# Routed expert layers: where PE and DVE read which expert owns a block

## The chip, the cores and the metric

The kernel runs on one core of a Trainium2 chip. The metric is the device time of one execution in microseconds (us). The core has five engines with a program each: TensorE (PE), VectorE (DVE), ScalarE (ACT), GpSimd (POOL) and SyncE (SP). They meet only at semaphores. PE's array and the weight loads that go ahead of its matmuls are shown apart, as PE and PEld. The sequencer of an engine, which takes the instructions in order, waits at semaphores and does the work on registers itself, is shown with a q behind the engine's name (PEldq, DVEq).

## What is computed

Eight sequences of 371 rows of 128 features go through four layers, each an attention block and a mixture of experts, all in float32. The change is in the experts. Of the first layer the reference has, cut to the core:

```python
gate_probs = jax.nn.softmax(xf @ gate_w + gate_b, -1)
w, idx = jax.lax.top_k(gate_probs, 2)
w = w / jnp.sum(w, axis=-1, keepdims=True)
cw = jnp.sum(jax.nn.one_hot(idx, 16) * w[..., None], axis=1)
he = jnp.einsum('nd,edh->enh', xf, expert_w1) + expert_b1[:, None, :]
te = swiglu5(he, ...)        # clip, g*sigmoid(alpha*g)*(u+shift)
oe = jnp.einsum('enh,ehd->end', te, expert_w2) + expert_b2[:, None, :]
y = jnp.einsum('ne,end->nd', cw, oe)
```

The four expert layers differ: L0F has 16 experts and a shared one, width 96, swiglu5; L1F 8 experts, width 512, relu, with biases; L2F 8 experts, width 512, silu gate, no biases; L3F 8 experts and a shared one, width 256, silu gate, no biases.

## The kernel before

`routed_experts` (line 691) computes a layer for the chosen experts alone. The tokens come in two groups of 12 tiles. For each group the router's choice is turned into a place for every token and choice, the tokens are scattered by expert to a DRAM buffer (POOL, line 1202), and the buffer is cut into blocks of 128 rows. Each block belongs to one expert, its **owner**. DVE writes the owners as integers to `owners` once the routing is done; who owns a block is known only at run time. There are 39 blocks a group in L0F and 31 in the others, so 78 and 62 a layer.

`ITEMS` is the list that the engines work through: 12 token tiles for the shared expert (where there is one), the blocks of both groups, and 12 more tiles for the shared expert. The loop over the items is unrolled when the program is built. `owner_of` (line 784) reads one owner from SBUF to a register of the engine that calls it; it becomes a TENSOR_LOAD, a register operation and a check of the range. The register then gives the address of the owner's weights or biases in SBUF, through `of`. PE needs it in every routed layer, DVE only where there are biases (L0F, L1F), ACT only in L0F, for the factor in its tanh.

For step i, with a lead of 2 items in L0F and 1 elsewhere, PE's program is:

1. `turn_block` (line 823): transpose the rows of block i+LEAD+1. It waits at line 820 until ACT has copied the block before.
2. `owner_of` for item i+LEAD (line 784).
3. `project` (line 840 in L0F, 843 elsewhere): the block times its owner's first weights, into `hid_bank`. It waits at line 833 for ACT's copy of the block.
4. `turn_hidden` (line 851): transpose item i's hidden rows. It waits at line 849 for ACT's copy of the item before, and for DVE to have finished the hidden rows.
5. `output` (line 864): the item before, times its owner's second weights. The register is used a second time here.

DVE's program for step i in L0F is: `owner_of` for item i+2, `hidden` (line 1075, adds the bias), `glue` for i+1 (line 1089), `clip` for i+2 (line 1083, uses the same register), `gate` for i+1 (line 1095). In L1F it is `owner_of`, `hidden` (line 1071) and `evict` (line 1107). L2F and L3F have no read on DVE; its `hidden` is line 1066. In the second half of the blocks a `combine` (lines 1121 and 1123) stands at the end of every third step of L0F and every second of the others, twelve times: it waits for a tile of the first group to be gathered back (POOL, line 1212) and adds it to the residual. The twelve combines of the second group follow the loop.

ACT copies the turned blocks (line 908), the turned hidden rows (line 936) and in L0F the outputs (line 916), and computes the tanh in L0F (line 929), for which it reads the owner itself.

An instruction whose semaphore isn't there yet holds the sequencer of its engine and all that follows it.

Of the kernel before, what the change touches and what calls it, by code (L numbers as in the profile page):

```python
# [32 lines left out]
GT = GB * T3  # L33
# [657 lines left out]
def routed_experts(k, pos, layer):  # L691
# [3 lines left out]
    kind, E, R, FT, PJ, bias = g["kind"], g["routed"], g["rows"], g["tiles"], g["proj"], g["bias"]  # L695
# [68 lines left out]
    n = len(ITEMS)  # L764
    first = len(owned)
    blocks = 2 * NB
    LEAD = 2 if swiglu else 1
# [5 lines left out]
    def is_block(i):  # L773
        return ITEMS[i][0] == "block"
# [4 lines left out]
    def hid_bank(i, p=0):  # L779
        return 1 + i % 4 if swiglu else 1 + 2 * (i % 2) + p  # L780

    def owner_of(eng, i):
        c = ITEMS[i][1]
        return eng.value_load(owners[0:1, c // NB, c % NB:c % NB + 1], min_val=0, max_val=E - 1)

    def of(arr, e):
        return arr[:, bass.ds(e, 1)] if not isinstance(e, int) else arr[:, e:e + 1]

    def pe(eng):
# [35 lines left out]
        def project(i, e):  # L825
            if i >= (4 if swiglu else 2):
                if swiglu:
                    eng.wait_ge(biased, i - 3)
                else:
                    eng.wait_ge(h1_ready, i - 1)  # L830
            if is_block(i):
                c = ITEMS[i][1]
                eng.wait_ge(xs_ready, c + 1)
                x = xsT[:, c % 3, :]
            else:
                b, t = divmod(ITEMS[i][1], T3)
                x = xT[:, b, t * P:(t + 1) * P]
            w = of(w1, e).rearrange("p a f -> p (a f)")
            if swiglu:
                m = eng.matmul(ps[:, hid_bank(i), 0:PJ * F], x, w, start=True, stop=True)  # L840
            else:
                for p in range(PJ):
                    m = eng.matmul(ps[:, hid_bank(i, p), 0:F], x, w[:, p * F:(p + 1) * F], start=True, stop=True)  # L843
            m.then_inc(hid, 1)
# [35 lines left out]
        experts_of = {}  # L880
        for i in range(-LEAD - 1, n + 1):
            if 0 <= i + LEAD + 1 < n and is_block(i + LEAD + 1):
                turn_block(ITEMS[i + LEAD + 1][1])
            if 0 <= i + LEAD < n:
                experts_of[i + LEAD] = owner_of(eng, i + LEAD) if is_block(i + LEAD) else E
                project(i + LEAD, experts_of[i + LEAD])
            if 0 <= i < n:
                turn_hidden(i)
            if 0 <= i - 1 < n:
                output(i - 1, experts_of.pop(i - 1))  # L890
# [78 lines left out]
    def dve(eng):  # L969
# [91 lines left out]
        def hidden(i, e):  # L1061
            if silu:
                eng.wait_ge(half, i + 1)
                if i >= 2:
                    eng.wait_ge(h_turned, i - 1)
                eng.tensor_tensor(h1[:, i % 2, :], gated[:, i % 2, :], ps[:, hid_bank(i, 1), 0:F], ALU.mult).then_inc(h1_ready, 1)  # L1066
            elif relu:
                eng.wait_ge(hid, i + 1)
                if i >= 2:
                    eng.wait_ge(h_turned, i - 1)  # L1070
                eng.tensor_tensor(h1[:, i % 2, :], ps[:, hid_bank(i), 0:F],
                                  of(b1.rearrange("p (e f) -> p e f", e=N), e).rearrange("p a f -> p (a f)"), ALU.add).then_inc(h1_ready, 1)
            else:
                eng.wait_ge(hid, i + 1)
                eng.tensor_tensor(hb[:, i % 2, :], ps[:, hid_bank(i), 0:PJ * F],
                                  of(b1.rearrange("p (e f) -> p e f", e=N), e).rearrange("p a f -> p (a f)"), ALU.add).then_inc(biased, 1)
# [9 lines left out]
        def glue(i):  # L1086
            eng.wait_ge(tanhed, i + 1)
            eng.wait_ge(clipped, 2 * i + 2)
            eng.scalar_tensor_tensor(sg[:, i % 2, :], th[:, i % 2, :], 1.0, gc[:, i % 2, :], ALU.add, ALU.mult).then_inc(glued, 1)
# [76 lines left out]
            eng.wait_ge(limits, 8)  # L1166
        eng.sem_inc(set_up, 1)
        eng.wait_ge(assigned, 2)
        experts_of, waiting = {}, list(range(2 * GT))
        for i in range(-LEAD, n + 1):  # L1170
            if 0 <= i + LEAD < n:
                j = i + LEAD
                experts_of[j] = E if not is_block(j) else owner_of(eng, j) if bias else 0
                hidden(j, experts_of[j])
            if swiglu and 0 <= i + 1 < n:
                glue(i + 1)
            if swiglu and 0 <= i + LEAD < n:
                clip(i + LEAD, experts_of.pop(i + LEAD))
            if swiglu and 0 <= i + 1 < n:
                gate(i + 1)  # L1180
            if 0 <= i - 1 < n and not (swiglu and is_block(i - 1)):
                evict(i - 1, experts_of.pop(i - 1, E))
            gone = i - first - NB - 8
            if waiting[0] < GT and gone >= 0 and gone % (3 if swiglu else 2) == 0 and waiting[0] < gone // (3 if swiglu else 2) + 1:
                combine(waiting.pop(0))
# [1436 lines left out]
```

## Time and profile before

| | us |
|---|---|
| median of 3 runs | 2811.44 |
| lowest and highest | 2808.69, 2817.70 |
| the profiled execution, its own time | 2816.16 |
| its span, first to last instruction | 2814.6 |

| engine | busy us | share of the span | instructions |
|---|---|---|---|
| PE, matmuls | 2155.3 | 77% | 24308 |
| PE, weight loads | 1629.2 | 58% | 24308 |
| DVE | 1349.4 | 48% | 4126 |
| ACT | 919.6 | 33% | 2268 |
| POOL | 655.9 | 23% | 647 |

The profile is of one execution. Register operations and waits don't count as busy; they are found under their line, with the q engines. A matmul in float32 is done as two passes, each with a weight load, so one `project` of L0F counts as two instructions. The granted clock (PEclk) is the share of 2.4 GHz that TensorE was given: 1.0 is 2.4 GHz and 0.5 is 1.2 GHz, and a number between is a mix over time. In the chain and in the waits "issue" is time in which an engine waited for nothing that the profile shows. The block loops of the four expert layers lie at about 1189 to 1347 (L0F), 1549 to 1690 (L1F), 2265 to 2456 (L2F) and 2654 to 2762 us (L3F).

### The profile page before, as it was taken

What the parts mean: (1) busy time and instruction counts of PE and PEld (TensorE: products, weight loads), DVE (VectorE), ACT (ScalarE), POOL (GpSimd) and SP (SyncE); (2) the same over time, 40 slices, a digit from 0 to 9 for tenths busy, and PEclk for the clock granted to TensorE, in tenths of its full rate; (3) what the DMA queues carried; (4) which work ended last, traced back from release to release, by engine and by line L of the source; (5) the groups of instructions that cost most, each with busy time, mean ns of one, the idle gap of its engine ahead of it and who ended that gap; (6) DMA issues with size and microseconds to landing.
All of it is one profiled execution on the core that took longest, in us unless ns stands there. A gap on an engine that the chain in (4) does not pass through costs nothing.

```text
span 2814.6 us, 67114 instructions
## 1 busy us (share of the span) xinstructions
PE 2155.3 (77%) x24308; PEld 1629.2 (58%) x24308; DVE 1349.4 (48%) x4126; ACT 919.6 (33%) x2268; POOL 655.9 (23%) x647
## 2 busy tenths in 40 slices
PE   4888888888888885688373991889889489926795
PEld 2777777777777774555253771444444356614785
DVE  4556466556556464666564353332332423425444
ACT  3333433434333432255230330322322034413252
POOL 1112112112112121523324333000000341241634
PEclk6899999999999997666585995999999589968798
DMA  8000000000000001223130222000000021100232
GB/s 253 2 2 3 4 2 4 2 3 3 3 3 3 3 2 52 78 74 83 34 127 29 75 74 79 0 1 0 0 0 0 16 66 51 48 25 1 60 97 70
DMA packets 115710, 101.00 MB, mean 36 GB/s; under 512 B 15113, under 2 KB 106401, under 8 KB 114145
## 3 DMA queue, kind: packets, MB, share of 16 engines
q1 hardware_dynamic: 99010, 72.19, 8.4%
q0 software_dynamic: 16384, 24.47, 3.1%
q8 instruction: 214, 3.51, 0.5%
q14 instruction: 102, 0.84, 0.1%
HBM read 55.29 MB, written 41.20 MB: 34 GB/s over the span
## 4 chain that ended last, share of the span: by engine, by line
PE 48%; issue 22%; DVE 10%; POOL 9%; ACT 3%; DMA 2%; POOLq 1%; DVEq 1%; ACTq 0%; SPq 0%
PE psum L843 8%; PE psum L864 6%; PE psum L1714 5%; PE psum L1694 4%; PE psum L2045 4%; POOL routed_x L1202 3%; PE psum L851 3%; PE psum L1948 3%; PE psum L1723 2%; POOL scratch L1212 2%; PE psum L840 2%; POOL scratch L2428 1%; PE psum L823 1%; POOLq L136 1%; DMA scratch<-routed_y,scratch 1%
## 5 line engine op out<-in xcount | busy, mean ns | idle before, releaser
L1948 PE MATMUL psum<-w_l 64*64 64x64 f32 (+1 forms) x13824 | 495.5, 225 | 74.4 <-DVE w_l L2382 29.1
L1948 PEld LDWEIGHTS psum<-w_l 64*64 64x64 f32 x13824 | 458.6, 137 | 122.8 <-issue 103.6
L1212 POOL DMA_INDIRECT scratch<-routed_y,scratch x192 | 197.9, 1031 | 469.4 <-DMA routed_y<-scratch 308.2
L843 PE MATMUL psum<-w_l,scratch 128*128 x620 | 252.8, 523 | 0.8 <-ACT scratch L908 0.6
L864 PE MATMUL psum<-w_l,scratch 128*128 (+3 forms) x1540 | 246.2, 292 | 0.0
L1202 POOL DMA_INDIRECT routed_x<-scratch x192 | 201.3, 1048 | 150.6 <-DVE scratch L1042 93.3
L864 PEld LDWEIGHTS psum<-w_l,scratch 128*128 128x128 f32 (+1 forms) x1540 | 212.6, 204 | 7.5 <-ACT scratch L936 0.4
L1066 DVE TENSOR_TENSOR scratch<-scratch,psum 128x256 f32<-128x256 f32 (+1 forms) x148 | 78.8, 533 | 240.0 <-ACT scratch L923 240.0
L2215 ACT COPY w_l<-psum 128x512 f32<-128x512 f32 (+1 forms) x240 | 130.0, 542 | 182.2 <-PE psum L1948 181.8
L2045 PE MATMUL psum<-scratch 128*128 128x128 f32 x768 | 123.8, 338 | 58.6 <-issue 24.2
L851 PEld LDWEIGHTS psum<-ident,scratch 128*128 128x128 f32 (+1 forms) x770 | 102.7, 144 | 106.6 <-issue 62.9
L1767 ACT ACTIVATE scratch<-psum 128x742 f32<-128x742 f32 (+1 forms) x96 | 75.7, 788 | 269.2 <-PE psum L1714 269.2
L851 PE MATMUL psum<-ident,scratch 128*128 128x128 f32 (+1 forms) x770 | 148.5, 290 | 10.8 <-DVE scratch L1095 9.7
L2045 PEld LDWEIGHTS psum<-scratch 128*128 128x128 f32 x768 | 120.6, 251 | 60.3 <-issue 60.3
L216 POOL TENSOR_TENSOR ln_rs<-ln_ve,neghalf 128x3 f32<-128x3 f32 x34 | 29.0, 854 | 495.8 <-DVE ln_ve L212 495.8
L1714 PE MATMUL psum<-scratch 128*128 128x371 f32 (+1 forms) x384 | 142.9, 498 | 0.0
L1694 PE MATMUL psum<-scratch 128*128 128x371 f32 x384 | 130.6, 501 | 15.4 <-ACT scratch L1754 14.6
L233 PE MATMUL psum<-ident,xn 128*128 128x128 f32 x102 | 19.2, 302 | 159.0 <-DVE xn L223 153.2
L2421 POOL TENSOR_TENSOR scratch<-scratch,w_l 128x512 f32<-128x512 f32 x25 | 26.3, 1052 | 491.7 <-DVE scratch L2262 491.7
L843 PEld LDWEIGHTS psum<-w_l,scratch 128*128 128x128 f32 x620 | 104.8, 193 | 40.9 <-issue 34.8
L823 PE MATMUL psum<-ident,scratch 128*128 128x128 f32 x264 | 82.2, 311 | 57.1 <-DMA scratch<-routed_x 56.1
L923 ACT ACTIVATE scratch<-psum 128x256 f32<-128x256 f32 (+1 forms) x148 | 70.2, 475 | 166.5 <-PE psum L843 166.5
(318 smaller groups left out, 3896.7 us busy)
## 6 DMA issues: line engine op xcount, KB each, us to landing
scratch<-routed_x SPq DMA_DIRECT2D x60, 256.0 KB, 3.2
routed_y<-scratch SPq DMA_DIRECT2D x60, 256.0 KB, 2.4
routed_x<-zeros SPq DMA_DIRECT2D x1, 4992.0 KB, 21.1
routed_y<-zeros SPq DMA_DIRECT2D x1, 4992.0 KB, 38.1
w_l<-in_l1f_w SPq DMA_DIRECT2D x2, 2048.0 KB, 13.6
w_l<-in_l2f_w SPq DMA_DIRECT2D x1, 4096.0 KB, 17.9
routed_x<-scratch POOLq DMA_INDIRECT x192, 2.3
scratch<-routed_y,scratch POOLq DMA_INDIRECT x192, 2.5
```

What stands on the lines that cost most here:

```text
L823: eng.transpose(ps[:, 0, 0:P], xs[:, ld % XSLOTS, c % NB % 4, :], k.ident[:]).then_inc(xs_turned, 1)
L843: m = eng.matmul(ps[:, hid_bank(i, p), 0:F], x, w[:, p * F:(p + 1) * F], start=True, stop=True)
L851: m = eng.transpose(ps[0:R, 5, f * P:(f + 1) * P], h1[:, i % 2, f * R:(f + 1) * R], k.ident[:])
L864: m = eng.matmul(ps[:, 6 + i % 2, 0:D], hT[:, i % 2, f, :], of(w2, e)[:, :, f, :].rearrange("p a d -> p (a d)"), start=f == 0, stop=f == F ...
L1066: eng.tensor_tensor(h1[:, i % 2, :], gated[:, i % 2, :], ps[:, hid_bank(i, 1), 0:F], ALU.mult).then_inc(h1_ready, 1)
L1202: eng.indirect_dma_start(k.xs_dram, bass.IndirectOffsetOnAxis(at[0:r, gr, t, c:c + 1], 0), xn[0:r, gr, t, :], None).then_inc(k.scattered[g ...
L1212: eng.indirect_dma_start(got[0:r, slot, c, :], None, k.y_dram, bass.IndirectOffsetOnAxis(at[0:r, gr, t % GT, c:c + 1], 0)).then_inc(k.gath ...
L1694: m = eng.matmul(ps[:, j, 0:L], q[:, half, g, t * P:(t + 1) * P], kT[:, 1 - half, 4 * g + j, 0:L], start=True, stop=True)
L1714: m = eng.matmul(ps[0:ROWS[t], j, 0:L], kT[:, 1 - half, 4 * g + j, t * P:t * P + ROWS[t]], qm[:, g, 0:L], start=True, stop=True)
L1948: m = eng.matmul(out(p)[h], lhsT(p)[h], rhs(p)[h], start=start, stop=stop)
L2045: i = eng.matmul(wide(bank)[:, p, :], both[:, x, p, :], diagonals[:, x, p, :], start=True, stop=True)
L2215: eng.copy(XX[:, x, j:], squares(x)[:, j:]).then_inc(xt_copied, 1)
```

## The change

PE reads the owner of the next item behind the product of this one: the read for item i+LEAD+1 follows `project(i+LEAD)` and stands ahead of `turn_hidden(i)`. DVE reads the owner of the next item as the last thing but `combine` in its step, and that of the first item ahead of the loop. `hidden`, `project` and all others take the register that was read one step before. ACT's reads stay where they are. Nothing that is computed and no wait changes.

```diff
@@ PE, the loop over the items @@
             if 0 <= i + LEAD + 1 < n and is_block(i + LEAD + 1):
                 turn_block(ITEMS[i + LEAD + 1][1])
             if 0 <= i + LEAD < n:
-                experts_of[i + LEAD] = owner_of(eng, i + LEAD) if is_block(i + LEAD) else E
                 project(i + LEAD, experts_of[i + LEAD])
+            if 0 <= i + LEAD + 1 < n:
+                experts_of[i + LEAD + 1] = owner_of(eng, i + LEAD + 1) if is_block(i + LEAD + 1) else E
             if 0 <= i < n:
                 turn_hidden(i)
@@ DVE, the loop over the items @@
-        experts_of, waiting = {}, list(range(2 * GT))
+        experts_of, waiting = {0: E if not is_block(0) else owner_of(eng, 0) if bias else 0}, list(range(2 * GT))
         for i in range(-LEAD, n + 1):
             if 0 <= i + LEAD < n:
-                j = i + LEAD
-                experts_of[j] = E if not is_block(j) else owner_of(eng, j) if bias else 0
-                hidden(j, experts_of[j])
+                hidden(i + LEAD, experts_of[i + LEAD])
...
             if 0 <= i - 1 < n and not (swiglu and is_block(i - 1)):
                 evict(i - 1, experts_of.pop(i - 1, E))
+            if 0 <= i + LEAD + 1 < n:
+                experts_of[i + LEAD + 1] = E if not is_block(i + LEAD + 1) else owner_of(eng, i + LEAD + 1) if bias else 0
             gone = i - first - NB - 8
             if waiting[0] < GT and gone >= 0 and gone % (3 if swiglu else 2) == 0 and waiting[0] < gone // (3 if swiglu else 2) + 1:
                 combine(waiting.pop(0))
```

PE in the middle of L0F's blocks, before. TENSOR_LOAD and the two ISA rows behind it are one read of an owner; an ISA row of line 840 or 864 sets the address from the register.

```order
L823 MATMUL psum<-ident,scratch 128x128 [waits l0f_xsT_ready,l0f_xs_landed3]
L784 TENSOR_LOAD scratch
L784 ISA x2
L840 ISA [waits l0f_xsT_ready,l0f_biased]
L840 MATMUL psum<-w_l,scratch 128x192
L851 MATMUL psum<-ident,scratch 96x128 [waits l0f_hT_ready,l0f_h1_ready]
L864 ISA [waits l0f_block_out,l0f_hT_ready]
L864 MATMUL psum<-w_l,scratch 128x128
```

The same place of PE's program after the change.

```order
L823 MATMUL psum<-ident,scratch 128x128 [waits l0f_xsT_ready,l0f_xs_landed3]
L840 ISA [waits l0f_xsT_ready,l0f_biased]
L840 MATMUL psum<-w_l,scratch 128x192
L784 TENSOR_LOAD scratch
L784 ISA x2
L851 MATMUL psum<-ident,scratch 96x128 [waits l0f_hT_ready,l0f_h1_ready]
L864 ISA [waits l0f_block_out,l0f_hT_ready]
L864 MATMUL psum<-w_l,scratch 128x128
```

The read has gone from between the block's transpose (line 823) and its product (line 840) to between that product and the transpose of the hidden rows (line 851). It is so in each block of all four layers, with line 843 for 840 in the three others.

DVE in L0F, at an item with a combine (`gathered1` is one of four slots for gathered rows), before.

```order
L1095 TENSOR_TENSOR scratch<-scratch 128x96 [waits l0f_h_turned,l0f_glued]
L1121 SCALAR_TENSOR_TENSOR scratch<-scratch,h 128x128 [waits gathered1]
L1123 SCALAR_TENSOR_TENSOR h<-scratch 128x128 [waits l0f_combined]
L784 TENSOR_LOAD scratch
L784 ISA x2
L1075 ISA [waits l0f_hidden]
L1075 TENSOR_TENSOR scratch<-psum,w_l 128x192
```

And after; its lines are one further down here.

```order
L1096 TENSOR_TENSOR scratch<-scratch 128x96 [waits l0f_h_turned,l0f_glued]
L784 TENSOR_LOAD scratch
L784 ISA x2
L1122 SCALAR_TENSOR_TENSOR scratch<-scratch,h 128x128 [waits gathered1]
L1124 SCALAR_TENSOR_TENSOR h<-scratch 128x128 [waits l0f_combined]
L1076 ISA [waits l0f_hidden]
L1076 TENSOR_TENSOR scratch<-psum,w_l 128x192
```

The read has moved from behind the combine to ahead of it. In an item without a combine there is nothing between `gate` and the next read, and DVE's order is what it was.

## Rows read from the trace of the kernel before

**Rows 1.** busy time in the four block loops; (x) counts instructions.

```profile
core 0: us, PE busy (x) PEld busy (x) DVE busy (x) ACT busy (x) POOL busy (x), PEclk, DMA share, GB/s
1190.00:1346.00 156.00, 133.94 (x459) 89.50 (x460) 102.86 (x405) 79.27 (x303) 44.91 (x44) 0.61 0.28 77
1550.00:1690.00 140.00, 139.93 (x882) 105.85 (x883) 64.12 (x138) 51.12 (x120) 44.40 (x43) 0.98 0.25 70
2265.00:2450.00 185.00, 184.14 (x970) 123.98 (x970) 61.73 (x132) 78.78 (x176) 45.31 (x44) 0.99 0.20 55
2655.00:2762.00 107.00, 106.94 (x672) 93.05 (x671) 44.11 (x142) 55.77 (x183) 44.97 (x44) 0.98 0.34 94
```

**Rows 2.** the chain that ended last within L0F's loop, shares by line.

```profile
by line: PE psum L840 33.7%; PE psum L864 16.4%; issue 16.4%; PE psum L851 9.1%; PE psum L823 7.2%; DVE scratch L1083 5.1%; DVEq L784 2.7%; DVE scratch L1089 2.5%; DVE scratch L1095 1.6%; DVE scratch L1075 1.4%; DVE h L1123 1.4%; DVE scratc
```

**Rows 3.** waits of that loop: us in total, times, longest.

```profile
PEld psum L840 <- issue: 45.0, 76, 1.2
...
DVE scratch L1075 <- PE psum L840: 36.8, 64, 1.3
...
PE psum L840 <- issue: 14.1, 38, 0.8
PEld psum L851 <- DVE scratch L1095: 13.8, 35, 1.0
```

**Rows 4.** reads (line 784) in L0F: ns min/median/max, first and last start.

```profile
L784 PEldq TENSOR_LOAD <-scratch x78: 297/306/632, 1189.3 to 1345.8; - x78
L784 DVEq TENSOR_LOAD <-scratch x78: 298/305/779, 1189.8 to 1348.0; - x78
```

**Rows 5.** one read by PE and its next step, at 1233 us.

```profile
L784 PEldq TENSOR_LOAD <-scratch x1: 302/302/302, 1233.1 to 1233.1; - x1
...
L833 PEldq EVENT_SEMAPHORE  x1: 51/51/51, 1233.8 to 1233.8; - x1
```

**Rows 6.** timeline of PE's weight loads in L0F: start, us, what, idle before.

```profile
1231.72 0.50 PEld L840 LDWEIGHTS psum<-w_l,scratch 128*128 128x128 f32 x2 [0.27 <-issue]
1232.56 0.16 PEld L851 LDWEIGHTS psum<-ident,scratch 128*96 128x96 f32 x1 [0.34 <-DVE scratch L1095]
...
1233.99 0.50 PEld L840 LDWEIGHTS psum<-w_l,scratch 128*128 128x128 f32 x2 [0.62 <-issue]
```

**Rows 7.** timeline of PE's matmuls in the same stretch.

```profile
1233.36 0.42 PE L823 MATMUL psum<-ident,scratch 128*128 128x128 f32 x1
1234.00 1.00 PE L840 MATMUL psum<-w_l,scratch 128*128 x2 [0.22 <-issue]
1234.80 0.42 PE L851 MATMUL psum<-ident,scratch 128*96 128x128 f32 x1
1235.01 0.42 PE L864 MATMUL psum<-w_l,scratch 97*128 x1
```

**Rows 8.** timeline of DVE in the same stretch.

```profile
1233.17 0.36 DVE L1075 TENSOR_TENSOR scratch<-psum,w_l 128x192 f32<-128x192 f32 x1 [0.67 <-PE psum L840]
...
1234.27 0.25 DVE L1095 TENSOR_TENSOR scratch<-scratch 128x96 f32<-128x96 f32 x1
1235.16 0.36 DVE L1075 TENSOR_TENSOR scratch<-psum,w_l 128x192 f32<-128x192 f32 x1 [0.64 <-PE psum L840]
```

**Rows 9.** the owner reads in L3F.

```profile
L784 PEldq TENSOR_LOAD <-scratch x62: 297/301/404, 2654.9 to 2762.2; - x62
```

**Rows 10.** pieces of the chain in L3F: start, us, what.

```profile
2700.98 0.87 PE psum L843 x4
...
2702.62 0.99 PE psum L843 x4
```

**Rows 11.** pieces of the chain in L0F, round a combine.

```profile
1302.39 0.30 DVEq L784
...
1303.02 0.07 DVEq L1075
```

**Rows 12.** busy time in 20 us of L0F, columns as in rows 1.

```profile
1270.00:1290.00 20.00, 15.48 (x66) 10.02 (x66) 13.30 (x53) 11.42 (x44) 8.61 (x9) 0.83 0.34 95
```

## Prediction

> **What bounds the kernel now.** I read the stretches of the four expert layers' block loops first [rows 1]. In the second and third layer (L1F, L2F) TensorE is busy in 139.93 of 140 us and 184.14 of 185 us at a granted clock of 0.98 and 0.99. In the fourth (L3F) it is busy too, 106.94 of 107 us. In the first (L0F) it is not: 133.94 of 156 us, at a clock of 0.61, so mostly at 1.2 GHz. Whatever this change gives has to come from L0F, and a little from L3F.
>
> Next, the chain that ended last within L0F's loop [rows 2]: line 840, the product of a block with its owner's first weights, has 33.7% of 156 us, "issue" has 16.4% (25.6 us), and DVE's own reads of an owner 2.7% (4.2 us). "Issue" means that nothing the profile shows held the engine. The waits say where [rows 3]: the weight load of line 840 had 45.0 us of it before it, in 76 pieces for 77 blocks, and the matmuls of line 840 still 14.1 us. DVE waits 36.8 us for line 840, and the transposes of line 851 wait 13.8 us for DVE's gate (line 1095).
>
> What stands ahead of line 840 in PE's program is the register read of line 784. Its load alone takes a median 0.31 us on PE and on DVE [rows 4], and it is followed by a register operation and a range check. For one block: the load begins at 1233.1 and the next step of PE's program (line 833) at 1233.8 [rows 5], so the whole read holds PE's sequencer some 0.65 us. In that time it hands nothing to the array. The array shows it [rows 6, 7]: line 823's transpose starts at 1233.36, line 840 at 1234.00, 0.64 us later, with the weight load idle for 0.62 us. When nothing waits, as between lines 851 and 864 (1234.80 and 1235.01), starts are 0.21 us apart, though each lasts 0.42. So line 840 stood 0.43 us late.
>
> **PE in L0F: the read goes behind line 840.** The same three instructions now follow a product that is already queued, which takes 1.00 us [rows 7]. What is queued behind the read there is line 851 with its waits, then line 864 and line 823. In half of the items line 851 is waiting for DVE anyway (1232.56, idle 0.34 [rows 6]), which is later than line 840's 1231.72 + 0.65; there the read costs nothing. In the others line 851 needs only to be queued before line 840's second pass is through, and the 0.65 us read just about fits under 1.00 us. If that cover were gone, up to 0.65 us would come back.
>
> What is late next is a loop that takes in two items, since DVE works on item i+2's product before it gates item i+1. Line 840 start to DVE's line 1075: 1234.00 to 1235.16, 1.16 us. Line 1075 to the end of line 1095: 1233.17 to 1234.27 + 0.25, 1.35 us. Then 0.05 us to line 851, and from line 851's weight load at 1232.56 to line 840 at 1234.00, 1.44 us [rows 6 to 8]. That is 4.00 us for two items, 2.00 for one; the loads of all blocks give (1345.8 - 1189.3) / 77 = 2.03 [rows 4], so this loop explains the pace. With line 840 starting 0.43 us sooner the loop takes 3.57, 1.79 an item: 0.21 us less. Twelve of the 77 items also carry a combine; for the 65 others I take 65 x 0.21 = **13.7 us**. Bounds: nothing, if another loop of the same length stands behind (ACT reads the owner too, ahead of its tanh, and is not changed); and all of DVE's wait for line 840, 36.8 us, since once that is gone DVE is the bound.
>
> A rule of the Trainium skill speaks against this gain ("Advanced Engine Details and Errata", Sequencer Loop): other engine instructions can be read and queued while a control instruction runs. By it the read would cost L0F nothing already and the term would be 0; rows 5 to 7 show that here nothing for the array is queued during a read, because the queue had run empty. The same skill gives a register load a floor of some 600 ns ("DMA: Bandwidth & Descriptors", Latency and other measured facts). The trace has half of that for the load and about that for the whole read; by 600 ns for the load alone the read would be near 0.95 us and hardly fit under line 840.
>
> **PE in L1F and L2F.** The same read is there in each block, and the array has no gap to close [rows 1]: the sequencer is ahead of it. Moving the read removes nothing. It costs nothing either, since per block the sequencer does the same steps and the array's queue stays filled. The very first block of each of the two layers has its read between the first transpose and the first product, with nothing in flight: at most 0.65 us each; together **1 us**, between 0 and 1.3.
>
> **PE in L3F.** One block takes (2762.2 - 2654.9) / 61 = 1.76 us [rows 9]; the array needs some 1.65, as from 2700.98 to 2702.62, and in the next block the four passes of line 843 take 0.99 instead of 0.87 [rows 10]. That is PE's sequencer being just late with line 843, behind the same read. All of it is 0.11 x 61 = 6.7 us. But the sequencer is nearly full here wherever the read stands: its work for one block is unchanged. I take **3 us**; bounds -6 (lines 851 and 864 become late by as much as line 843 was, 0.1 us a block) and +6.7.
>
> **DVE.** Its loop was: read, line 1075, ..., line 1095, combine. It is: line 1075, ..., line 1095, read, combine. In items without a combine the order is word for word the same, so nothing changes. In the twelve items with a combine (lines 1121 and 1123, tiles of the first group; L1F has twelve too) the read used to start only when the combine was through: 1302.39, 0.30 us for the load, and line 1075's first step at 1303.02, 0.63 us later, on the chain [rows 11]. Now it runs while line 1095 is waiting or working, and the combine starts perhaps 0.3 us later for it. At best the 4.2 us that DVE's reads have on the chain [rows 2] come back, and the read can also be late under the combine: I take **3 us**, bounds 0 and 4.2. In L1F TensorE is the bound and DVE has time: nothing.
>
> **Sum.** 13.7 + 1 + 3 + 3 = 20.7 us. No transfer, no queue of SP or POOL and no wait value is moved; the stores and gathers behind a layer start as much sooner as its blocks end, so the gain goes through. The profiled execution took 2816.2 us around a span of 2814.6: 2795.5. The median of the three runs is 2811.4, and 4.7 lower than the profiled one: 2790.7, so **2791 us**.
>
> **Rivals.**
> (a) The order takes the gain back: the read ahead of line 851 holds lines 864 and 823 and the copies that ACT makes of them, and ACT's own read and tanh set the same pace as now. For it: ACT's loop passes PE's read at either place. Against: line 840 lies in DVE's loop, which explains 2.00 of 2.03. Left over: the 1 us, and 3 us here or there: 2803 to 2811, say 2807, no change.
> (b) Slower: line 840's cover is too short. In the half of the items where line 851 does not wait for DVE (39 of 77), it becomes late by 0.65 + 0.10 (its own steps) - 0.50 (line 840's two weight loads, [rows 6]) = 0.25 us, and the loop through ACT passes that on: 10 us in L0F, with 6 us in L3F, 16 us against no gain: 2827. It decides from the point where a read takes longer than the array has work queued at line 840.
> (c) The clock. Between 1270 and 1290, at a granted clock of 0.83, the array did 66 matmuls in 20 us against 459 in 156 us (58.8 in 20) in the whole loop [rows 1, 12]. At six matmuls a block that is 1.82 us. If the closed gaps let L0F run at 2.4 GHz throughout, an item gains about 0.2 us more, 77 x 0.2 = 15 us: 2776. The Trainium skill has this as a rule ("TensorE: Matmul & The Clock Gate", What's actually happening): the slow clock is the default and a busy array is released from it. Against: the array is counted busy in 86% of the loop already, and is still mostly held.
> (d) The change does nothing because the read has moved only in name: for PE the instructions as built rule it out, since the read stands behind line 840 in every block; for DVE it is so in all items but the twelve of a layer that carry a combine.
>
> **Chances.** Forecast 0.58 (2780 to 2802), (a) 0.22, (b) 0.08, (c) 0.12. A difference of under 0.3% (8.4 us, 2803 to 2820) is about what a measurement of this kernel cannot tell from none. Faster: 0.58 + 0.12 + a share of (a) that ends just under 2803: 0.71; within 0.3%: 0.21; slower: 0.08. The range leaves out (b) above and the far end of (c) below: 2774 to 2811.
>
> **What would show it.** In L0F's loop the weight load of line 840 should have lost most of its 45.0 us of "issue", DVE's wait for line 840 should fall from 36.8 to some 20 us, the period from 2.03 to 1.82 or so, and the wait of line 851 for DVE should grow. Between reads and line 1075 in items with a combine, DVE's read should leave the chain. L1F and L2F should keep their time, with TensorE busy throughout, and a block of L3F should take 1.66 to 1.74 us. I am wrong if "issue" only moves from line 840 to line 851, or if ACT's line 929 takes DVE's place as the last wait.

## The result, and the profile after

The change takes 2798.3 us, the median of four runs (2797.69 to 2799.24), against 2814.4 of the four runs of before that were made with it: a ratio of 0.9945, 95% interval 0.9926 to 0.9965. It is 16.1 us faster. The forecast was 20.7 us and 2791 us, with a range of 2774 to 2811.

The profiled span fell from 2814.6 to 2797.7 us. For the four block loops I read when the first and the last block are transposed (line 823), in both traces. This is line 823 after the change, in the four layers (count, ns min/median/max, first and last start):

```profile
L823 PE MATMUL psum<-ident,scratch x78: 274/299/448, 1188.5 to 1327.9; 128*128 128x128 f32 x78
...
L823 PE MATMUL psum<-ident,scratch x62: 272/273/446, 1531.0 to 1669.7; 128*128 128x128 f32 x62
...
L823 PE MATMUL psum<-ident,scratch x62: 272/273/448, 2248.0 to 2438.1; 128*128 128x128 f32 x62
...
L823 PE MATMUL psum<-ident,scratch x62: 272/273/421, 2637.1 to 2744.5; 128*128 128x128 f32 x62
```

| from the first to the last block, us | before | after |
|---|---|---|
| L0F | 156.2 | 139.4 |
| L1F | 140.9 | 138.6 |
| L2F | 190.9 | 190.1 |
| L3F | 107.3 | 107.5 |

L0F gives 16.8 us, with 2 us more in the few items that follow its last block. L1F gives 2.2, L2F 0.8, L3F nothing. That is more than the span shows, since the stages between differ from run to run: from the last block of L1F to the first of L2F it is 575.3 us before and 578.3 after. It is 575.2 in experiment e3, which has the reads of L1F as the change has them, and 578.3 in e2, which has PE's where they were before, so this does not belong to the change. For this reason the experiments below are compared by their loops first.

The same two stretches as in [rows 1] for L0F and L3F, and the chain in L0F's loop, to be held against [rows 2] (its lines are one higher after the change, but for PE's):

```profile
core 0: us, PE busy (x) PEld busy (x) DVE busy (x) ACT busy (x) POOL busy (x), PEclk, DMA share, GB/s
1190.00:1328.00 138.00, 111.39 (x459) 73.33 (x458) 102.67 (x402) 77.26 (x301) 44.72 (x44) 0.83 0.31 88
2638.00:2745.00 107.00, 106.61 (x671) 91.03 (x670) 45.36 (x142) 57.12 (x183) 44.91 (x44) 0.98 0.34 94
...
by line: issue 27.2%; DVE scratch L1084 21.2%; DVE scratch L1090 10.1%; DVEq L784 7.5%; DVE scratch L1096 5.9%; PE psum L840 5.4%; PE psum L864 5.0%; PE psum L851 3.2%; DVEq L1076 2.7%; DVE scratch L1076 2.7%; DVE scratch L1122 2.4%; DVEq L
```

Before, the chain in L0F was PE: line 840 alone had 33.7% of it. After, line 840 has 5.4%, and the chain is DVE: its clips (L1084), its glue (L1090), its gate (L1096) and its own read (DVEq L784, 7.5%). The granted clock of the stretch rose from 0.61 to 0.83. The waits, against [rows 3]:

```profile
PEld psum L851 <- DVE scratch L1096: 51.3, 76, 1.5
...
DVE scratch L1076 <- issue: 18.0, 53, 0.7
...
DVE scratch L1076 <- PE psum L840: 6.1, 14, 0.8
...
PEld psum L840 <- issue: 1.3, 7, 0.3
```

The weight load of line 840 had 45.0 us of "issue" ahead of it and has 1.3; that in front of its matmuls, 14.1 us, is below 0.2. DVE's wait for line 840 went from 36.8 to 6.1 us. Line 851 waits 51.3 us for DVE's gate where it waited 13.8. Ahead of DVE's own line 1076 (1075 before) there are now 18.0 us of "issue". DVE's timeline, with what it waited for at the end of a line, shows what that is:

```profile
1228.55 0.36 DVE L1076 TENSOR_TENSOR scratch<-psum,w_l 128x192 f32<-128x192 f32 x1 [0.67 <-PE psum L840]
1228.82 0.25 DVE L1090 SCALAR_TENSOR_TENSOR scratch<-scratch 128x96 f32<-128x96 f32 x1
1229.16 0.57 DVE L1084 TENSOR_SCALAR scratch<-scratch 128x96 f32<-128x96 f32 x2
1229.65 0.25 DVE L1096 TENSOR_TENSOR scratch<-scratch 128x96 f32<-128x96 f32 x1
1230.21 0.36 DVE L1076 TENSOR_TENSOR scratch<-psum,w_l 128x192 f32<-128x192 f32 x1 [0.31 <-issue]
```

From 1228.55 to 1230.21, 1.66 us, DVE waits for no one: 1.35 us of work, then 0.31 us in which its sequencer is still at the read. I found no turn with a read in it that is shorter by more than 0.01 us, and half of the blocks have a period of under 1.74 us. The mean over 77 is (1327.9 - 1188.5) / 77 = 1.81 us (2.03 before).

### The profile page after: what moved, and what is told of

Same layout as the page of the kernel before. It is cut to its first block, busy times and chain, and to the rows that moved or that the text cites. A ratio compares the mean times of both kernels' runs of the same rounds, so it can differ in the third digit from the quotient of the medians.

```text
span 2797.7 us, 67114 instructions
## 1 busy us (share of the span) xinstructions
PE 2131.2 (76%) x24308; PEld 1609.2 (58%) x24308; DVE 1350.6 (48%) x4126; ACT 919.2 (33%) x2268; POOL 656.8 (23%) x647
## 4 chain that ended last, share of the span: by engine, by line
PE 45%; issue 23%; DVE 11%; POOL 9%; ACT 3%; DMA 2%; POOLq 1%; DVEq 1%; ACTq 0%; SPq 0%
PE psum L843 8%; PE psum L864 5%; PE psum L1715 5%; PE psum L1695 4%; PE psum L2046 4%; POOL routed_x L1203 4%; PE psum L1949 3%; PE psum L851 3%; PE psum L1724 2%; POOL scratch L1213 2%; POOL scratch L2429 1%; DVE scratch L1084 1%; POOLq L136 1%; PE psum L823 1%; ACT scratch L1755 1%
## 5 line engine op out<-in xcount | busy, mean ns | idle before, releaser
L864 PEld LDWEIGHTS psum<-w_l,scratch 128*128 128x128 f32 (+1 forms) x1540 | 203.0, 197 | 8.9 <-ACT scratch L937 0.4
L1695 PE MATMUL psum<-scratch 128*128 128x371 f32 x384 | 131.8, 505 | 14.1 <-ACT scratch L1755 13.3
## 6 DMA issues: line engine op xcount, KB each, us to landing
w_l<-in_l1f_w SPq DMA_DIRECT2D x2, 2048.0 KB, 13.5
```

What stands on the lines that cost most here:

```text
L864: m = eng.matmul(ps[:, 6 + i % 2, 0:D], hT[:, i % 2, f, :], of(w2, e)[:, :, f, :].rearrange("p a d -> p (a d)"), start=f == 0, stop=f == F ...
L1695: m = eng.matmul(ps[:, j, 0:L], q[:, half, g, t * P:(t + 1) * P], kT[:, 1 - half, 4 * g + j, 0:L], start=True, stop=True)
```

## Experiments

Loops in us, from the first to the last line 823. Ratios are to runs of the kernel before made beside them; where there is one run, there is no ratio.

| kernel | median us | ratio, 95% interval | L0F | L1F | L2F | L3F |
|---|---|---|---|---|---|---|
| before | | | 156.2 | 140.9 | 190.9 | 107.3 |
| the change | 2798.3 | 0.9945 (0.9926 to 0.9965) | 139.4 | 138.6 | 190.1 | 107.5 |
| e1_pe_only | 2796.8 | 0.9919 (0.9899 to 0.9939) | 141.0 | 139.2 | 190.1 | 106.0 |
| e2_dve_only | 2815.6 | 0.9997 (0.9985 to 1.0008) | 154.6 | 139.5 | 190.7 | 107.2 |
| e3_pe_not_l3f | 2790.8 | 0.9915 (0.9886 to 0.9945) | 138.0 | 138.8 | 190.0 | 105.8 |
| e4_sp_later | 2790.4 | 0.9906 (0.9886 to 0.9927) | 137.8 | 138.9 | 190.0 | 103.1 |
| e5_warm | 2803.9 | 0.9956 (0.9939 to 0.9972) | 147.0 | 140.8 | 190.8 | 107.2 |
| e6_twice_new | 2869.1 | | 165.3 | 149.8 | 191.5 | 143.7 |
| e7_act_evict | 2794.3 | 0.9918 (0.9891 to 0.9945) | 138.8 | 138.3 | 191.0 | 106.2 |
| e8_dve_mid | 2806.4 | 0.9969 (0.9953 to 0.9985) | 148.6 | 138.8 | 190.1 | 107.3 |
| e9_warm_after | 2792.2 | 0.9925 (0.9909 to 0.9942) | 137.6 | 138.4 | 190.1 | 107.0 |
| e10_no_read_pe | 2786.7 | | 137.7 | 138.8 | 190.1 | 100.1 |
| e11_no_read_dve | 2776.4 | | 125.9 | 138.8 | 190.1 | 106.0 |
| e12_best | 2789.6 | 0.9902 (0.9886 to 0.9919) | 137.6 | 138.2 | 191.1 | 101.8 |

The same code in L0F gives 139.4, 138.0 and 137.8 us (the change, e3, e4), and in L3F 107.5, 106.0 and 106.0 (the change, e1, e11). A difference between two loops of under 2 us says nothing here.

### Which half of the change gives the time

e1 moves PE's reads alone:

```diff
             if 0 <= i + LEAD < n:
-                experts_of[i + LEAD] = owner_of(eng, i + LEAD) if is_block(i + LEAD) else E
                 project(i + LEAD, experts_of[i + LEAD])
+            if 0 <= i + LEAD + 1 < n:
+                experts_of[i + LEAD + 1] = owner_of(eng, i + LEAD + 1) if is_block(i + LEAD + 1) else E
```

> PE's reads moved as in the change, DVE's left where they were. Theory: PE's read ahead of line 840 was the cost, so this keeps 13 to 15 of the 16 us: about 2800 us, and L0F's loop (first to last line 823) takes 141 to 143 us, against 156.2 before and 139.4 with the whole change. Rival: the gain is mostly the twelve combines that no longer hold DVE's read; then this gives 4 us at most, 2810 us.

e2 moves DVE's alone; its PE is that of before.

```diff
-        experts_of, waiting = {}, list(range(2 * GT))
+        experts_of, waiting = {0: E if not is_block(0) else owner_of(eng, 0) if bias else 0}, list(range(2 * GT))
...
+            if 0 <= i + LEAD + 1 < n:
+                experts_of[i + LEAD + 1] = E if not is_block(i + LEAD + 1) else owner_of(eng, i + LEAD + 1) if bias else 0
             gone = i - first - NB - 8
```

> DVE's reads moved as in the change, PE's left ahead of line 840. Theory: 2 to 4 us faster than before, 2808 to 2811 us, since twelve reads of 0.63 us leave the chain and PE's loop remains; L0F's loop 152 to 154 us. Rival (the combines are the gain): 12 us or more, 2800 us.

PE's half takes L0F's loop from 156.2 to 141.0 us, DVE's from 156.2 to 154.6, and together it is 139.4: 15.2 and 1.6 make 16.8. The rival, that the combines held the time, is out: e2 as a whole can't be told from before. The part of DVE is within what two runs of one loop differ by, so it is 1.6 us or nothing. The whole times say the same: e1's ratio (0.9919) is not above the change's (0.9945).

In L1F each half by itself takes 1.4 to 1.7 us and both take 2.2. e5 below, with both reads in their old place, has 140.8 there as before has, and all runs with either moved, but for the two reads a block of e6, have 138.2 to 139.5. The gain is small, but it can be located. Line 823 of the first six blocks and the busy time of the stretches behind it, before:

```profile
L823 PE MATMUL psum<-ident,scratch x6: 272/421/447, 1548.4 to 1560.0; 128*128 128x128 f32 x6
...
1548.00:1560.00 12.00, 10.82 (x42) 6.62 (x43) 3.06 (x5) 3.01 (x8) 9.26 (x10) 0.67 0.36 107
1560.00:1690.00 130.00, 130.00 (x845) 99.59 (x843) 61.07 (x133) 48.58 (x113) 36.69 (x36) 1.00 0.25 70
```

And after the change:

```profile
L823 PE MATMUL psum<-ident,scratch x6: 272/345/446, 1531.0 to 1540.9; 128*128 128x128 f32 x6
...
1531.00:1541.00 10.00, 9.53 (x43) 5.83 (x44) 3.06 (x5) 3.01 (x8) 7.69 (x8) 0.76 0.36 109
1541.00:1670.00 129.00, 129.00 (x843) 99.41 (x842) 61.13 (x133) 48.30 (x113) 37.85 (x37) 1.00 0.26 71
```

The first five periods take 11.55 us before and 9.84 after, 10.3 with PE's half alone (e1) and 10.7 with DVE's (e2). Nearly all the others are 2.30 us in both, at a granted clock of 1.00; together they differ by 0.5 us. So 1.7 of the 2.2 us come from the start of the loop, where the array isn't full yet and runs in part at 1.2 GHz. The 0.8 us of L2F lie wholly in its first four periods, 10.8 us before and 10.0 after; the 56 behind the fifth take 176.9 us in every run.

### How much of it is the clock

The granted clock in L0F rose with the change. To raise it without moving a read, e5 gives the kernel before two more transposes a block, into the bank that line 840 then overwrites, ahead of the read, where the array idles:

```diff
             if 0 <= i + LEAD < n:
+                if swiglu and is_block(i + LEAD) and i + LEAD >= 4:
+                    eng.wait_ge(biased, i + LEAD - 3)
+                    for _ in range(2):
+                        eng.transpose(ps[:, hid_bank(i + LEAD), 0:P], k.tri[:], k.ident[:])
                 experts_of[i + LEAD] = owner_of(eng, i + LEAD) if is_block(i + LEAD) else E
                 project(i + LEAD, experts_of[i + LEAD])
```

> The kernel before, with its reads where they were, and in each block of L0F two more 128-column transposes ahead of the read, in the time in which the array idles before line 840 (their result is overwritten by line 840). The granted clock of L0F's loop was 0.61 before and 0.83 after the change. Theory: the gain comes from the read leaving the path; the clock follows it, and gives a part of it only. Then a busier array with the reads in place raises the clock but takes 2 to 6 us off the loop (156.2 us before), or nothing if the extra columns stand in the way. Rival: the clock is the gain; then the loop falls to 145 us or less.

e9 has the same four lines ahead of `project` in the changed kernel.

> The whole change, with the two more 128-column transposes a block in L0F of the run e5. Of the four corners three are known: L0F's loop takes 156.2 us (reads in place, clock 0.61), 147.0 (in place, 0.97), 139.4 (moved, 0.83). Theory: with the reads moved DVE's own turn of 1.66 us is the bound and the clock has nothing left to give: 136 to 140 us at a clock over 0.95. Then moving the reads is worth 8 to 10 us at a full clock, and the clock 9 us only while the reads are in place. Rival: the two add up; then 130 us.

L0F's stretch in e5 and in e9 (columns as in [rows 1]), and in between two waits of e5, whose line 1079 is line 1075 of before:

```profile
1186.00:1333.00 147.00, 114.57 (x617) 78.84 (x615) 102.92 (x404) 78.92 (x303) 46.18 (x44) 0.98 0.31 84
...
PEld psum L840 <- issue: 42.3, 74, 0.9
...
DVE scratch L1079 <- PE psum L840: 24.2, 52, 0.9
...
1185.00:1323.00 138.00, 109.36 (x618) 78.58 (x619) 103.82 (x405) 77.64 (x303) 46.40 (x45) 0.98 0.33 91
```

| L0F's loop, us (granted clock) | clock as it came | two transposes more |
|---|---|---|
| reads in place | 156.2 (0.61) | 147.0 (0.98) |
| reads moved | 139.4 (0.83) | 137.6 (0.98) |

With the reads in place the higher clock gives 9.2 us, net of what the two transposes cost, more than the 2 to 6 that I expected and less than the 11 of the rival. The waits of e5 show that it doesn't touch the gap: 42.3 us of "issue" still stand ahead of line 840's weights, and DVE waits 24.2 us for it. Moving the reads gives 9.4 us at a full clock and 16.8 as the clock comes. With the reads moved, the clock has no more than 1.8 us left to give. So the two don't add up: both shorten PE's part of the loop, and once the reads are moved the loop ends at DVE's turn. At a full clock on both sides the change is worth 9.4 us; the other 7.4 of its 16.8 it gives only because the kernel before ran L0F at 0.61, and the clock rose with the change though the columns that the kernel computes are the same. That is not a clean split into two causes: the moved reads at a clock that stays at 0.61 were not run, and in e5 and e9 the wait for `biased` also stands further ahead.

### What the moved read still costs, and what bounds L0F now

e10 takes PE's reads out, e11 those of DVE in L0F. Their blocks get owners fixed when the program is built, so PE leaves out the choice of weights at run time in the one, DVE that of biases and limits in the other. Each is one run.

```diff
-                experts_of[i + LEAD + 1] = owner_of(eng, i + LEAD + 1) if is_block(i + LEAD + 1) else E
+                experts_of[i + LEAD + 1] = (ITEMS[i + LEAD + 1][1] % NB * E // NB) if is_block(i + LEAD + 1) else E
```

> The whole change, and PE does not read at all: it takes owners fixed when the program is built, so the blocks use the wrong experts' weights on PE. Theory: at its new place the read is free in L0F, since DVE is the bound: the loop stays at 137 to 139.5 us. L1F and L2F stay (138 and 190 us), L3F falls from 107.5 to 101 to 103 us, since its sequencer has room then. If L0F falls under 135, the moved read still costs something there.

> The whole change, and DVE does not read in L0F: it takes owners fixed when the program is built, so the biases and limits are of the wrong experts. Theory: DVE's read is the bound that is left, some 0.31 us of each turn of 1.66: L0F's loop falls from 139.4 us to 122 to 132, with a turn of 1.4 to 1.55 us between combines. If it stays over 136, PE's or ACT's loop is as long as DVE's.

Without PE's reads L0F's loop is 137.7 us, as with them at their new place (137.8 to 139.4): there the moved read is free. Without DVE's it is 125.9 us. The read that the change left in DVE's turn costs 12 to 13.5 us, nearly as much as what PE's gave back. DVE in e11:

```profile
1222.15 0.36 DVE L1076 TENSOR_TENSOR scratch<-psum,w_l 128x192 f32<-128x192 f32 x1 [0.21 <-PE psum L840]
...
1223.26 0.25 DVE L1096 TENSOR_TENSOR scratch<-scratch 128x96 f32<-128x96 f32 x1
1223.72 0.36 DVE L1076 TENSOR_TENSOR scratch<-psum,w_l 128x192 f32<-128x192 f32 x1 [0.20 <-PE psum L840]
```

This turn takes 1.57 us, no longer the 1.66 of one with a read, and between turns DVE waits 0.20 us for line 840: PE is next.

e6 reads twice at PE's new place.

```diff
             if 0 <= i + LEAD + 1 < n:
                 experts_of[i + LEAD + 1] = owner_of(eng, i + LEAD + 1) if is_block(i + LEAD + 1) else E
+                if is_block(i + LEAD + 1):
+                    owner_of(eng, i + LEAD + 1)
```

> The whole change, and each read of PE is done twice at its new place. Theory: one read is under line 840's passes and the wait for DVE, the second is not wholly: L0F's loop gets 0.1 to 0.3 us a block longer, 147 to 162 us (139.4 with one), L3F, where PE's sequencer is nearly full, 0.6 us a block, 145 us (107.5), L1F and L2F nothing (139 and 190 us). If the sequencer had room to spare in L3F, that loop would not grow.

The second read costs 25.9 us in L0F (0.34 a block), 36.2 in L3F (0.59 a block, nearly the whole of a read) and 11.1 in L1F, where I expected nothing. Only L2F has room for it: 191.5 us against 190.1, and the 1.4 us are all in its first four periods. So PE's new place covers one read and hardly more: rival (b) of the prediction, that the cover is too short, is wrong for one read and right for two. In L0F the chain is PE again, at 1.2 GHz throughout:

```profile
by line: PE psum L840 29.8%; PE psum L864 28.4%; PE psum L851 19.6%; issue 13.2%; PE psum L823 10.0%
...
1190.00:1320.00 130.00, 113.97 (x365) 78.65 (x366) 79.93 (x313) 62.60 (x238) 35.13 (x34) 0.50 0.27 75
```

### Other places for a read

e8 puts DVE's read in L0F between the clips and the gate, e7 puts ACT's read ahead of the copy of the output instead of behind it:

```diff
@@ e8, DVE @@
                 clip(i + LEAD, experts_of.pop(i + LEAD))
+            if swiglu and 0 <= i + LEAD + 1 < n:
+                experts_of[i + LEAD + 1] = E if not is_block(i + LEAD + 1) else owner_of(eng, i + LEAD + 1)
             if swiglu and 0 <= i + 1 < n:
                 gate(i + 1)
@@ e7, ACT @@
                 copy_hidden(i)
+            if swiglu and 0 <= i + LEAD < n:
+                owned_by[i + LEAD] = owner_of(eng, i + LEAD) if is_block(i + LEAD) else E
             if swiglu and 0 <= i - 1 and is_block(i - 1):
                 evict_block(i - 1)
```

> The whole change, but in L0F DVE reads the next owner between its clips (line 1083) and its gate (line 1095), so that the read runs while the two clips, 0.57 us, are computed, and not behind the gate. Theory: DVE's read of some 0.6 us is what keeps line 1075 waiting now (7.5% of the chain in the loop is the read, 18.0 us of issue stand ahead of line 1075): a turn of DVE falls from 1.67 to 1.5 us and L0F's loop from 139.4 to 128 to 134 us, 2787 to 2792 us in all. Rival: PE's or ACT's loop is of the same length; then 137 us or more. If the gate becomes late by the read, more than 139.4.

> The whole change, and ACT reads its owner in L0F ahead of the copy of the output (line 916) instead of behind it. After the change the chain in L0F's loop is DVE's own: its turn of 1.35 us and its read. ACT's read is then not on the path. Theory: the same as the change within 2 us, 2797 us, L0F's loop 138 to 141 us. Rival: ACT's tanh (line 929) sets the pace of DVE's glue; then the loop falls to 130 us or so.

e8 loses 9.2 us of the gain in L0F. The read is not hidden by the clips, since DVE's sequencer is hardly ahead of its datapath: it hands over the second clip and is through with the read 0.32 us after that clip has ended, and the gate stands behind it. The gate is what line 851 waits for. DVE's timeline in e8, and the wait:

```profile
1231.85 0.57 DVE L1084 TENSOR_SCALAR scratch<-scratch 128x96 f32<-128x96 f32 x2
1232.74 0.26 DVE L1096 TENSOR_TENSOR scratch<-scratch 128x96 f32<-128x96 f32 x1 [0.32 <-issue]
...
DVE scratch L1096 <- issue: 25.1, 69, 0.7
```

Behind the gate, where the change has it, the read delays only DVE itself. The granted clock of the stretch fell with it, to 0.73.

e7 takes the wait of ACT's tanh (line 930) for DVE from 42.2 to 13.2 us, the largest wait there was on ACT, and the loop stays at 138.8. It was slack: ACT now waits 30.3 us for PE at the copy of the output, where it waited 7.9.

### Why L3F gave nothing

Most blocks of L3F did become shorter with the change, 1.64 to 1.69 us where 1.64 and 1.78 had taken turns (with every eighth at 1.9). But every fourth rose to 1.9 or 2.0. In those PE's load of an owner takes twice its time. Two of PE's reads in the changed kernel, a long one and the next (ns min/median/max, start), and the pair of transfers on SP's timeline just ahead of the long one, a store of outputs and the load of four blocks:

```profile
L784 PEldq TENSOR_LOAD <-scratch x1: 597/597/597, 2666.0 to 2666.0; - x1
...
L784 PEldq TENSOR_LOAD <-scratch x1: 312/312/312, 2668.0 to 2668.0; - x1
...
2664.77 0.36 SPq L1234 DMA_DIRECT2D routed_y<-scratch  x1
2665.18 0.51 SPq L1227 DMA_DIRECT2D scratch<-routed_x  x1
```

Before, one of the 62 loads in L3F took over 0.4 us, and it took 404 ns [rows 9]; after, 16 did. Of PE's loads of over 0.4 us in the four loops 15 of 23 before and 34 of 45 after fall 0.4 to 1.1 us behind the issue of the load of four blocks (line 1227, 1226 before), in L3F after the change 12 of the 16, at 0.67 to 0.86. Of the others, two before and five after start 0.9 to 1.4 us behind the issue of a store that no load follows; the rest lie elsewhere, and for them I know no cause. The other way round it is as good as strict: of PE's loads that start 0.4 to 1.1 us behind the issue of a load of four blocks, before none of 15 was short, and after one of 35. ACT's loads in L0F show it too: 8 of the 9 in that interval after the change were long. e4 moves the transfers instead of the read: in L3F SP waits for one event more before it sends the pair.

```diff
                 eng.wait_ge(y_out, first + last_of(ld) + 1)
+                if layer == L3F:
+                    eng.wait_ge(h_turned, min(first + last_of(ld) + 3, n))
```

> The whole change, and in L3F SP sends its pair of transfers (the store of four blocks and the load of four) only when PE has also turned the hidden rows two items on, some 2.7 us later, so at another point of PE's step. Theory: PE's read of an owner takes 0.6 us instead of 0.3 when it falls 0.5 to 1.1 us behind SP's issue of the pair, as in every fourth block of L3F now; moved to another phase, the sixteen long reads in L3F go and the loop falls from 107.5 to 102 to 104 us, 2794 to 2795 us in all. Rival: the long reads come from something else that returns every fourth block, or the transfers are needed that early; then 107.5 us or more.

The loop is 103.1 us, 4.4 less, and its loads are (against the change's, above it):

```profile
L784 PEldq TENSOR_LOAD <-scratch x62: 297/311/730, 2637.1 to 2744.7; - x62
...
L784 PEldq TENSOR_LOAD <-scratch x62: 297/300/434, 2624.8 to 2728.0; - x62
```

One long load is left. The sixteen of the change lasted 4.6 us longer, taken together, than sixteen of 0.3 us, and the loop lost 4.4. e12 below has the same two lines: 4 long loads, 101.8 us. The kernels with the reads moved in L3F and SP as it was have 14 to 16 long loads and 106.0 to 107.5 us (the change, e1, e7, e8, e9, e11). So what took the gain in L3F is where the read falls in relation to SP's pair of transfers. That the two meet in time is shown; what in the chip makes the load slow then is not. Not run is SP's later pair with the reads in their old place; so it isn't excluded that a part of the 4.4 us comes from the later transfers themselves.

e3 puts PE's read in L3F back to its old place.

```diff
             if 0 <= i + LEAD < n:
+                if layer == L3F:
+                    experts_of[i + LEAD] = owner_of(eng, i + LEAD) if is_block(i + LEAD) else E
                 project(i + LEAD, experts_of[i + LEAD])
-            if 0 <= i + LEAD + 1 < n:
+            if 0 <= i + LEAD + 1 < n and layer != L3F:
```

> The whole change, but in L3F PE reads ahead of line 843 again. In L3F the change gave nothing: 107.26 us for the loop before, 107.48 after, though most blocks fell from 1.76 to 1.64 us and every fourth rose to 1.9 to 2.0. If the move is neutral there, this is the same as the change, 2798 us, with 107 us in L3F, and no long reads (0.6 us) in L3F.

L3F takes 105.8 us with 1 long load, within what two runs of one loop differ by from the change's 107.5. Moved, and with one long load, it is e4's 103.1, against 107.3 before. So the move without the long loads is worth some 3 to 4 us in L3F (4.2 against before, 2.7 against e3), and with them nothing. All the room there is what e10 shows, 100.1 us with no read at all, which is 1.64 us a block and what the array needs.

### All that helped in one

e12 is the change with the lines of e4, e7 and e9.

> All that helped in one: the change, the two more transposes a block in L0F (e5), ACT's read ahead of the output's copy (e7) and SP's transfers in L3F at another point (e4). Theory: L0F's loop 136 to 138 us, L3F's 103 us: 2785 to 2792 us, 0.991 of before or a little less. If DVE's turn is the bound in L0F, the first two add at most 2 us to the change.

Its loops in L0F and L3F are 137.6 and 101.8 us, and its ratio to before is 0.9902, 0.4% below the change's 0.9945, with an interval that ends below where the other begins. So it beats both kernels. e4 alone, with a ratio of 0.9906, can't be told from it, nor can e3 with 0.9915: their profiled executions reached the first block of L0F at 1183 to 1185 us, where e12 did at 1189.0, and no edit touches what comes before.

## Why the prediction came out right

**The place of the cost.** The step that a read holds PE's sequencer 0.65 us and that line 840 stands some 0.43 us late for it was right: with the read behind line 840 its 45.0 us of "issue" fell to 1.3, and line 840 from 33.7 to 5.4% of the chain. e1 shows that PE's reads are it, with 15.2 of 16.8 us.

**The size in L0F.** 13.7 us for the plain items and 3 for DVE's combines were forecast, 16.7; the loop lost 16.8, a period of 1.81 against the 1.79 worked out. The number holds, but its two terms were off in opposite ways. PE's part was 15.2 and not 13.7. DVE's was at most 1.6 and not 3, for one because only nine of the twelve combines lie within the stretch of the blocks (line 1121 is there nine times, the other three in the items behind them).

**What is late next.** Here a step failed. I had the loop over two items, through line 840 and DVE, at 3.57 us and took it as the bound after the change. It was not: as the array became denser the granted clock went from 0.61 to 0.83, the passes of line 840 became shorter, and what is left is DVE's own turn of 1.66 us. I named DVE as the bound only for the far end of the range. That the mean of 1.79 was met in spite of it is partly luck: DVE's turn is 1.66 us for about half of the blocks, 2.2 to 2.6 us for those with a combine, and 1.8 to 2.05 for some others. One of my signs failed for the same reason: DVE's read was to leave the chain, and it went from 2.7% of it (4.2 us) to 7.5% (10.4 us), since DVE's turn is the chain now.

**Rival (c), the clock,** came in by half. The clock did rise, to 0.83, and e5 and e9 show that a clock of 0.98 is worth 9.2 us with the reads in place and 1.8 with them moved. The forecast of 15 us on top was wrong since it left out DVE's turn. The rule that it was set beside, of the Trainium skill ("TensorE: Matmul & The Clock Gate", What's actually happening), agrees with the traces in its direction if the array's work is counted in matmuls: 459 in 156 us before, 459 in 138 after and 617 in 147 in e5, at a granted clock of 0.61, 0.83 and 0.98. The busy share of the profile goes the other way (86, 81 and 78%), since a matmul at the lower clock counts as busy for longer (line 823 in L0F has a median of 421 ns before and 299 after).

**The rule against the gain** ("Advanced Engine Details and Errata", Sequencer Loop, of the Trainium skill) holds where the array's queue is filled: in L2F a read costs nothing at either place. In L0F it did not help, as said.

**L3F.** 3 us were forecast and none came; e4 shows 3 to 4 us, the size forecast, once the loads keep their length. The term was sized by line 843 alone, and the longer loads of every fourth block were not thought of. The bounds, -6 and +6.7, held it.

**L1F and L2F.** "Moving the read removes nothing" holds for the filled part of the loop: its period of 2.30 us in L1F and of 3.16 in L2F is the same before and after. The term for the first blocks was too small: 1 us for both layers, at most 1.3, against 1.7 in the first five periods of L1F and 0.8 in L2F's first four. It counted one read of PE and put DVE's at nothing in L1F, where e2 shows 0.9 us of these periods for it. TensorE is busy in L1F for 139.93 of 140 us in [rows 1], and there was 1% to gain all the same.

**The sum.** The four loops lost 19.6 us where 20.7 were forecast for the whole, so the total is near for terms that were off in opposite ways: L1F and L2F gave 2 us more than forecast, L3F 3 less. The kernel as a whole lost 16.1 us. The range, 2774 to 2811, also held the 2807 of rival (a), no change; that the gain is there is told by the loop of L0F and by the ratio, and not by the range.

**Rival (a)** is out: L0F's loop lost 16.8 us with ACT's read where it was, and 30.3 with DVE's read gone too (e11, 125.9 us). So ACT's loop, with its read in it, is no longer than that, and e7 took nothing off by moving it.

## What to carry to other kernels

Where a register is loaded at run time, count the load and what follows it (0.65 us on PE and on DVE here) as time in which the engine's sequencer hands over nothing, and put it behind the longest piece of work that is already queued, not ahead of the product that another engine waits for. Price such a move twice: by the gap that closes, and by the turn of the engine that becomes the bound when it has, which here had the same read in it and would give 12 us more if that could go. And when a loop hardly moves though its gaps closed, look for a period in what is left: every fourth block pointed to the transfers of four blocks.

## What the runs showed of the hardware

- A register load from SBUF takes a median 0.30 us on PE and DVE, and on PE mostly 0.45 to 0.7 when it falls 0.4 to 1.1 us behind SP's issue of a pair of transfers. I had not expected a load by PE to feel another engine's DMA.
- A read holds the sequencer 0.65 us on DVE as on PE, but at the places that they have after the change PE's costs L0F nothing (e10) and DVE's 12 to 13.5 us (e11). In the turns shown DVE's sequencer is no more than a few tenths of a microsecond ahead: under 0.57 us of clips a read still held the gate by 0.32 us (e8). On PE in L2F two reads a block cost nothing behind the first four blocks (e6).
- Work for the array that nothing needs made the kernel faster: two transposes a block, 9.2 us in L0F, by the granted clock going from 0.61 to 0.98 (e5).
